# A gated attention block on one core: batches written out, side work respread, the fourth slot summed by TensorE

### Which function is being tuned?

```python
h = layernorm(x) * (1 + ca) + sa
q, k, v = h @ Wq, h @ Wk, h @ Wv
# a gate picks 2 of 4 routed experts for each token and head; rw holds the weights of all 6
qe, ke = expert projections of q and k, times mask       # mask = rw != 0
attn = softmax(qe @ ke.T / sqrt(32))                     # for each expert and head, 512 x 512
o = sum over experts of rw * (attn @ (v * mask))
x = x + ga * ((o * silu(h @ Wg)) @ Wo)
h = layernorm(x) * (1 + cb) + sb
x_q = ternary(h)                                         # +0.5 over 0.33, -0.5 under -0.33, else 0
x = x + gb * (x_q @ (ternary(W) + variation))
```

### Which lines change?

The loop over batches 1 to 6 is written out, so that every batch's waits are constants and no engine jumps. VectorE scales slot 3 in place, and TensorE transposes and sums four slots. The ternary moves from GpSimd (three instructions) to VectorE (two, with the factor -0.5 folded into the weights), the second norm from ScalarE to GpSimd. `hT` has two buffers, the rows of `x` for the next batch are loaded a batch earlier, and the side work, the norms and the routing (12 steps instead of 8) stand at other steps. The loads of queries for a head are issued at another place in the last two heads.

```diff
-FIRST_STATISTICS, FIRST_NORM = (1, 4), (2, 4)
-SECOND_STATISTICS, SECOND_NORM = (3, 5), (4, 2)
-LOGIT_EXP, ROUTING, ROUTING_STEPS, COUNTS = (5, 0), (5, 1), 8, (7, 2)
+FIRST_STATISTICS, FIRST_NORM, SECOND_STATISTICS = (0, 4), (1, 6), (3, 5)
+LOGIT_EXP, ROUTING, ROUTING_STEPS, TERNARY, COUNTS = (4, 3), (4, 4), 12, (6, 1), (7, 6)
...
 BESIDE = {
...
-    (1, 4): [("v", 3, 0)], (1, 5): [("PV", 3, -1)], (1, 6): [("vl", 0)], (1, 7): [("AT", 0, 0, 0)],
+    (1, 5): [("PV", 3, -1)], (1, 7): [("AT", 0, 0, 0), ("ao", 0, -1)],
...
-    (2, 4): [("ao", 0, -1)], (2, 6): [("ao", 1, -1)], (2, 7): [("AT", 1, 0, 0)],
...
+    (2, 4): [("ao", 1, -1)], (2, 5): [("vl", 0)], (2, 6): [("g", 0, 0)], (2, 7): [("AT", 1, 0, 0)],
...
-    (4, 3): [("AT", 2, 3, 0), ("hT", 1, 1)], (4, 4): [("q", 0, 1)], (4, 5): [("q", 1, 1)], (4, 6): [("h2T", 0, -1)],
-    (4, 7): [("AT", 3, 0, 0), ("lg", 1)],
-    (5, 0): [("AT", 3, 1, 0), ("h2T", 1, -1)], (5, 1): [("AT", 3, 2, 0)], (5, 2): [("qx", 7, 0)], (5, 3): [("AT", 3, 3, 0)],
-    (5, 5): [("PV", 1, 0)], (5, 6): [("ff", 0, -1)], (5, 7): [("AT", 4, 0, 0)],
...
-    (6, 5): [("ff", 1, -1)], (6, 6): [("k", 1, 1)], (6, 7): [("AT", 5, 0, 0)],
...
+    (5, 0): [("AT", 3, 1, 0), ("h2T", 0, -1)], (5, 1): [("AT", 3, 2, 0), ("h2T", 1, -1)], (5, 2): [("qx", 7, 0)],
...
+    (6, 4): [("k", 1, 1)], (6, 5): [("ff", 0, -1)], (6, 6): [("qx", 0, 1)], (6, 7): [("AT", 5, 0, 0)],
+    (7, 0): [("AT", 5, 1, 0)], (7, 1): [("AT", 5, 2, 0), ("ff", 1, -1)], (7, 2): [("qx", 1, 1)], (7, 3): [("AT", 5, 3, 0)],
...
-        hT = sb("hT", [P, KC, T])
+        hT = sb("hT", [P, 2, KC, T])
...
-        def iterations(eng, body):
-
-            body(-1, "pre")
-            body(0, "first")
-            with eng.Fori(1, NB - 1) as i:
-                body(i, "mid")
-            body(NB - 1, "last")
-            body(NB, "tail")
+        def iterations(body):
+
+            for i in range(-1, NB + 1):
+                body(i, kind_at(i))
...
-                        if (w, k) == (5, 1):
-                            taken(pool, i, kind, ("h2T", KC - 1, -1))
-                            pool.sem_inc(pool_passed, 1)
-                            nc.gpsimd.tensor_scalar(above, h2, TH_X, SC_X, ALU.is_gt, ALU.mult).then_inc(compared, 1)
-                        if (w, k) == (5, 2):
-                            nc.gpsimd.tensor_scalar(h2, h2, -TH_X, SC_X, ALU.is_lt, ALU.mult).then_inc(compared, 1)
-                        if (w, k) == (5, 3):
-                            pool.wait_ge(compared, i * 2)
-                            nc.gpsimd.tensor_tensor(h2, above, h2, ALU.subtract).then_inc(xq_ready, 1)
...
+                        if w == 4 and k < QT:
+                            pool.wait_ge(rstd_ready[1], i)
+                            last = nc.gpsimd.tensor_scalar(xh[:, k, :], xs[:, k, :], rstd[:, 1, k:k + 1],
+                                                           nbias[:, 1, k:k + 1], ALU.mult, ALU.add)
...
-                        if before and (w, j) == SECOND_NORM:
-                            normalise(i - 1, 1, xs, xh)
...
                 def mix(h, t):
 
-                    acc = probs[:, h % 2, t, 0, :]
-                    return nc.vector.scalar_tensor_tensor(acc, probs[:, h % 2, t, SUMS, :],
-                                                          coef[:, h % 2, t, SUMS:SLOTS], acc, ALU.mult, ALU.add)
+                    p = probs[:, h % 2, t, SUMS, :]
+                    return nc.vector.tensor_scalar(p, p, coef[:, h % 2, t, SUMS:SLOTS], None, ALU.mult)
...
+                def ternary():
+
+                    taken(dve, i, kind, ("h2T", KC - 1, -1))
+                    above = xh[:].rearrange("p t c -> p (t c)")
+                    h2 = h2T[:].rearrange("p k n -> p (k n)")
+                    link(nc.vector.tensor_scalar(above, h2, TH_X, None, ALU.is_gt))
+                    nc.vector.scalar_tensor_tensor(h2, h2, -TH_X, above, ALU.is_lt, ALU.subtract).then_inc(xq_ready, 1)
...
                         for k in range(QT):
-                            for s in range(SUMS):
+                            for s in range(SLOTS):
                                 last = mm(ps[:, P * k:P * (k + 1)], probs[:, n % 2, t, s, P * k:P * (k + 1)],
-                                          ident[:], s == 0, s == SUMS - 1, is_transpose=True)
+                                          ident[:], s == 0, s == SLOTS - 1, is_transpose=True)
```

More of the change, by code:

```diff
@@ L46 @@
 QG = H * R * D // P
-FIRST_STATISTICS, FIRST_NORM = (1, 4), (2, 4)
-SECOND_STATISTICS, SECOND_NORM = (3, 5), (4, 2)
-LOGIT_EXP, ROUTING, ROUTING_STEPS, COUNTS = (5, 0), (5, 1), 8, (7, 2)
+FIRST_STATISTICS, FIRST_NORM, SECOND_STATISTICS = (0, 4), (1, 6), (3, 5)
+LOGIT_EXP, ROUTING, ROUTING_STEPS, TERNARY, COUNTS = (4, 3), (4, 4), 12, (6, 1), (7, 6)
 PREPARES = ((2,), (3,), (4,), (5,), (6,), (7,), (H,), (H + 1,))
 DEPTH = 4
-TURNED_TAKEN, FOLD, FOLD_TAKEN = (5, 1), (5, 2), (5, 4)
+TURNED_TAKEN, FOLD, FOLD_TAKEN = (3, 6), (3, 6), (4, 4)
 ADDS = {3: 0, 5: 1, 6: 2, 7: 3}
@@ L131, in started @@
 def started(i, which):
[L133 to L136, removed]
+    return sum(sum(map(which, AUX[kind_at(k)])) for k in range(-1, i))
 def nth(i, kind, item, which):
@@ L145, in nth @@
     old = item[:-1] + (item[-1] + 1,)
-    kinds = {kind_at(i - 1)} if isinstance(i, int) else {"first", "mid"}
-    left = {sum(map(which, AUX[k][AUX[k].index(old) + 1:])) for k in kinds}
-    return started(i, which) + (-min(left))
+    a = AUX[kind_at(i - 1)]
+    return started(i, which) - sum(map(which, a[a.index(old) + 1:]))
 def latest(kind, *items):
@@ L318, in build @@
         summed = sem("summed")
-        compared = sem("compared")
         scores_full = sem("scores_full")
@@ L329, in build @@
         pool_chain = sem("pool_chain")
-        pool_passed = sem("pool_passed")
-        sp_passed = sem("sp_passed")
         FIRST_DMAS, LATER_DMAS = 4, 5
@@ L460, in body @@
                 for w in range(H):
-                    if w == 0 and kind != "pre" and after:
-                        aux_is_full(sp, i, kind, ("hT", KC - 1, 0))
-                        sp.dma_start(xn[:], rows_of(x, i + 1)).then_inc(x_for_norm, 16)
+                    if w == 4 and i + 2 < NB:
+                        aux_is_full(sp, i, kind, ("hT", KC - 1, 1))
+                        sp.dma_start(xn[:], rows_of(x, i + 2)).then_inc(x_for_norm, 16)
                     if w == 3 and before:
@@ L485, in body @@
                         sp.wait_ge(masks_stored, (i + 1) * 16 + 16)
-                        sp.sem_inc(sp_passed, 1)
                         load_for_masking(1, 0)
@@ L499, in body @@
                                 load_for_masking(rel, h)
-                    if w == 6 and after:
-                        continue
                     if w == H - 1 and after:
-                        taken(sp, i, kind, ("qx", 0, 1))
-                        load_queries(0)
                         load_fourfold(1, 2)
                         load_for_masking(1, 2)
+                    for rel, h in prepares(kind, w):
+                        taken(sp, i, kind, ("qx", h, rel))
+                        load_queries(h)
                     if w == H - 1 and before:
@@ L513, in body @@
                         load_gate(i, 0)
-                    for rel, h in prepares(kind, w):
-                        taken(sp, i, kind, ("qx", h, rel))
-                        load_queries(h)
                     if kind == "first" and w == 4:
                         sp.wait_ge(gates_stored, 16)
-            iterations(sp, body)
+            iterations(body)
             sp.wait_ge(out_stored, 16 * NB)
@@ L562, in mask_queries @@
                         nc.gpsimd.tensor_tensor(q4m[:, n, :], q4[:, a, :], M[:, a, n, :], ALU.mult).then_inc(q_masked, 1)
-                above = xh[:].rearrange("p t c -> p (t c)")
-                h2 = h2T[:].rearrange("p k n -> p (k n)")
                 def between(w, k):
@@ L573, in between @@
                     if after:
-                        if (w, k) == (2, 0):
+                        if (w, k) == (1, 0):
                             root(i + 1, 0)
+                        if (w, k) == (6, 3):
+                            mask_queries(1, 0)
                         if (w, k) == (6, 4):
                             low_of_k(0)
-                            mask_queries(1, 0)
                             low_of_k(1)
-                        if (w, k) == (7, 2):
+                        if (w, k) == (7, 0):
                             mask_queries(1, 1)
@@ L587, in between @@
                             nc.gpsimd.tensor_tensor(xs[:], xs[:], xh[:], ALU.add).then_inc(summed, 1)
-                        if (w, k) == (3, 4):
+                        if (w, k) == (4, 0):
                             root(i - 1, 1)
-                        if (w, k) == (5, 1):
-                            taken(pool, i, kind, ("h2T", KC - 1, -1))
-                            pool.sem_inc(pool_passed, 1)
```

(70 more changed lines are left out.)

### Where does the old version spend its time?

How to read it: one execution, slowest core, us unless ns; L and a number is a source line. 1 busy time by engine, 2 the same in 40 slices (tenths; PEclk the granted TensorE clock), 3 DMA queues, 4 the chain that set the end, 5 groups by cost and what they waited for, 6 DMA issues and landing times. The chain is left out here.

```text
span 1483.3 us, 25140 instructions
## 1 busy us (share of the span) xinstructions
PE 1264.8 (85%) x7040; PEld 799.5 (54%) x7040; DVE 1120.2 (76%) x1711; ACT 1008.5 (68%) x2676; POOL 873.8 (59%) x991
## 2 busy tenths in 40 slices
PE   4569989997899978997989978999779979999782
PEld 3335555654466554654556545665546545565552
DVE  0567888878698786887868886887868878878741
ACT  1267778775677866876767856778658776878540
POOL 0146556566766576656745657665756576657654
PEclk9688999998999999999999999999899999999996
DMA  5353326331543316333353315433164332633100
GB/s 140 107 150 84 102 67 164 95 101 44 144 115 98 97 47 170 103 83 79 83 149 100 102 45 148 112 97 95 44 161 110 85 86 69 169 92 82 48 15 18
DMA packets 99880, 144.72 MB, mean 98 GB/s; under 512 B 13064, under 2 KB 47752, under 8 KB 99728
## 3 DMA queue, kind: packets, MB, share of 16 engines
q1 hardware_dynamic: 99712, 142.86, 36.7%
q10 hardware_dynamic: 16, 0.02, 0.0%
HBM read 49.75 MB, written 9.19 MB: 40 GB/s over the span
## 5 line engine op out<-in xcount | busy, mean ns | idle before, releaser
L548 POOL TENSOR_SCALAR probs<-probs,coef 128x512 f32<-128x512 f32 x768 | 559.6, 748 | 433.9 <-DVE coef L898 432.6
L731 ACT ACTIVATE probs<-scores,nmax 128x512 f32<-128x512 f32 x1024 | 697.1, 695 | 170.4 <-DVE nmax L935 163.7
L935 DVE TENSOR_REDUCE nmax<-scores 128x2 f32<-128x1024 f32 x512 | 619.9, 1217 | 129.2 <-PE scores L1020 94.1
L1020 PE MATMUL scores<-keys,queries 128*128 128x512 f32 x1024 | 405.4, 480 | 62.5 <-ACT probs L731 51.6
L1020 PE MATMUL aux<-ident,probs 128*128 128x128 f32 x3072 | 399.9, 281 | 10.8 <-DVE probs L903 3.5
L1020 PEld LDWEIGHTS aux<-ident,probs 128*128 128x128 f32 x3072 | 345.5, 143 | 66.9 <-issue 49.8
L1020 PEld LDWEIGHTS scores<-keys,queries 128*128 128x128 f32 x1024 | 170.6, 197 | 198.9 <-issue 98.0
L903 DVE SCALAR_TENSOR_TENSOR probs<-probs,coef 128x512 f32<-128x512 f32 x256 | 257.7, 1007 | 9.4 <-POOL probs L548 9.4
L633 ACT ACTIVATE AT<-aux 128x512 f32<-128x512 f32 x256 | 155.3, 607 | 135.2 <-PE aux L1020 118.2
L731 ACT ACTIVATION_READ_ACCUMULATOR probs<-scores,nmax 128x1 f32 x1024 | 218.1, 213 | 0.0
L562 POOL TENSOR_TENSOR q4m<-q,M 128x512 f32<-128x512 f32 x128 | 156.9, 1245 | 80.3 <-DMA M<-mask_rows 80.0
(11 more groups left out here) (127 smaller groups left out, 1056.8 us busy)
## 6 DMA issues: line engine op xcount, KB each, us to landing
queries<-stage SPq DMA_DIRECT2D x512, 128.0 KB, 2.8
q<-q_rows SPq DMA_DIRECT2D x64, 256.0 KB
M<-mask_rows SPq DMA_DIRECT2D x128, 128.0 KB
keys<-kT SPq DMA_DIRECT2D x128, 128.0 KB, 2.7
xn<-x SPq DMA_DIRECT2D x8, 512.0 KB, 7.0
q_rows<-qT SPq DMA_DIRECT2D x8, 512.0 KB, 3.2
xs<-x SPq DMA_DIRECT2D x8, 512.0 KB, 10.3
out<-xh SPq DMA_DIRECT2D x8, 512.0 KB, 8.8
```

The costliest lines, as they stand in the source:

```text
L548: last = nc.gpsimd.tensor_scalar(e, e, coef[:, h % 2, t, s:s + 1], 1.0, ALU.mult, ALU.mult)
L731: e = nc.scalar.activation(probs[:, w % 2, t, s, :], tile[:, n, :], ACT.Exp, bias=nmax[:, w % 2, t, s:s + 1], accum_out=den[:, w % 2, t, s ...
L935: nc.vector.tensor_reduce(nmax[:, w % 2, t, s0:s0 + 2], tile[:], X, ALU.max, negate=True).then_inc(nmax_ready, 1)
L1020: return nc.tensor.matmul(out_, lhs, rhs, start=start, stop=stop, **kw)
```

### What were the times without the change?

| | before |
|---|---|
| median of 3 runs | 1484.65 us (1482.34 to 1494.64) |
| the profiled execution's own time | 1485.24 us |
| its span | 1483.3 us |
| mean granted TensorE clock | 0.941 |
| TensorE busy | 1264.8 us, 85% |
| VectorE busy | 1120.2 us, 76% |
| ScalarE busy | 1008.5 us, 68% |
| GpSimd busy | 873.8 us, 59% |

### Faster or slower?

Faster: a run takes 3.3% less time than it did.

The kernel after takes 1439.94 us in the median (1437.24 to 1441.04, 4 runs), against 1487.64 us for the kernel before: a ratio of 0.9674, with a 95% interval of 0.9627 to 0.9721. The profiled execution took 1441.04 us with a span of 1439.1 us; its mean granted clock is 0.967 (before 0.941).

What follows compares the result with a forecast made beforehand. TensorE was taken as the nearest bound in the steady batches. 112 - 51 - 13 - 25 - 7 - 28 = -12 us, with some 12 us more from register work, led to 1,460 us, range 1,415 to 1,508.

Steps and rivals of the forecast that it cites:

- other terms: Savings besides transposes and clock: ternary wait 51 us, loop's end 13, exponentials 25, tail 7, register work some 12.
- The added transposes: TensorE, 256 turned tiles: sixteen transposes instead of twelve, 0.44 us more each, 112 us added, almost all on the path.
- The wait for the ternary: TensorE, between second norm and product: a whole head put between takes off 7.3 us in each of seven batches, 51 us.
- The waits for exponentials: TensorE before scores, 43 us in all: lighter VectorE work and longer turns between scores take off over half, 25 us.
- The loop: Loop's end: constants for registers and no jump give some 13 us; register work leaving every engine's queue some 12 more.
- The clock: TensorE, no longer still for 7 us at once, holds about 0.98 instead of 0.96: 28 us of some 1,380 busy.
- The tail: Kernel's end: ternary's bare 3.64, 3.64 and 2.34 us become about 2.5 us with two VectorE instructions; 7 us go.

### Why was the prediction right, and where its terms were not?

**The main cause.** The kernel became faster, from 1487.6 to 1439.9 us, because TensorE, the nearest bound, lost 121 us of idle time (218.5 to 97.6 us of the profiled spans) while its work grew by only 77 us. The gain came from writing the batches out and from the new placing with the work moved beside it; the fourth slot's sum on TensorE is a cost. One part after the other: the kernel before with the loop written out alone took 1460.2 us, 29 us less; with all other changes added and the old sum kept, 1408.7 us, another 51.5 us less; with the fourth slot on TensorE as well, which is the kernel after, 31 us more. In the profiled spans the first step took away 21.7 us of idle time, the second 48.0 us and the third 51.2 us, but the third brought 104.3 us of transposes for it. The price of a step depends on the others: in the old placing the fourth slot cost 61 us (1521.4 against 1460.2 us).

**A part of the second step that is easily overlooked: which score tile a batch starts with.** A batch has 64 score tiles, which use three PSUM tiles in turn. The kernel before counts anew in each batch, so the last score tile of one batch and the first of the next use the same PSUM tile; the kernel after counts on:

```diff
-                            m = w * STEPS + j
+                            m = i * TILES + w * STEPS + j
...
-                            elif before:
-                                old = max(n for n in range(TILES) if n % RING == m)
-                                pe.wait_ge(exp_done, i * TILES + (old + 1 - TILES))
```

With the loop written out alone, TensorE waits 2.12 us for the exponentials of that tile at the start of each of seven batches, 14.8 us in all. In the new kernel, with three slots as with four, it waits for nothing there. The start of the seventh batch, with the loop written out and in the kernel after:

```profile
1072.98 1.14 PE L1016 MATMUL scores<-keys,queries 128*128 128x512 f32 x2 [2.12 <-ACT probs L727]
```

```profile
1061.92 0.71 PE L1002 MATMUL scores<-keys,queries 128*128 128x512 f32 x2
```

What this counting gives by itself was not tried.

**Direction and bound: right.** The forecast of 1,460 us named TensorE as the bound, with 20 us idle in 171 us, and work traded against waits there. After the change it is idle 3 us in 171. The measured time lies in the range of 1,415 to 1,508 us, and the gain of 47.7 us is about twice the forecast one. Set beside the two profiled spans, the forecast's 112 us of transposes were 102.7 us, its 28 us of clock 26.0 us, and its other terms, 108 us together, 120.9 us of idle time. Most of the difference lies in idle time, and some of these sizes came out by other causes than the forecast's.

**The added transposes: right as work, mis-sized as a price.** Forecast were 112 us "almost all on the path". TensorE's transposes did grow by 102.7 us. But with the old sum alone put back into the kernel after, the kernel took only 31 us less. The two profiled spans say where the rest was: 104.3 us more transposes, 51.2 us less idle, 19.5 us less for all the same other work, which makes 33.6 us, the difference of the spans. With three slots TensorE stood idle for 148.8 us, 47.0 us of it waiting for ScalarE to empty the bank of a turned tile; with four slots this wait is 15.2 us. So a good part of the added transposes fell into gaps. The forecast did take 25 us of waits and 28 us of clock off in other terms, but the wait for the bank, 6.4 us in the kernel before, stood in none. "Almost all on the path" is the step that failed most.

**The wait for the ternary: mechanism right, its worth alone smaller.** Forecast were 51 us for 7.3 us in each of seven batches. With the loop written out and only the product that waits for the ternary moved four steps later, the seven waits vanished from the trace, and the time fell by 28.5 us. TensorE's waits for exponentials before scores rose from 40.1 to 65.6 us in exchange: TensorE came sooner to score tiles that ScalarE had not yet read. In the whole change this did not happen, as those waits fell too. So here the wait gave its length less what the next wait took over.

**The waits for exponentials: taken off more than forecast, and by more causes.** 25 us of 51.6 were forecast to go, by lighter VectorE work and longer turns between scores; 44.7 went. They are 40.1 us with the loop written out, 29.3 us with four slots in the old placing, 16.0 us in the new kernel with three slots, 6.9 us with four. Without the 14.8 us at the starts of batches, which the first two have and the last two have not, they are 25.3, 14.5, 16.0 and 6.9 us. So with the fourth slot 9 to 11 us went, with the placing 8 to 9 us, and with the score tiles counted on the 14.8 us at the starts. Which of the many moved items did the placing's part was not tried.

**The loop: the sum about right, its working not.** 13 us for its end and 12 us for register work were forecast, 29 us measured. The 13 us were scaled up from 7.4 us of TensorE's waits in four batches. But these are two waits at the starts of batches, and the list of the whole kernel has no more of that name than these 7.4 us; at the other five starts TensorE waited for exponentials, as told above. All seven starts together had 19.9 us of waits in the kernel before and still 14.8 us with the loop written out: 5 us less. Of the 23.8 us between the two profiled spans 18.0 lie between the first and the last scores, and 5.7 ahead of the first scores, before any turn of the loop: 4.3 of these are a shorter wait for the load of a weight (12.9 us instead of 17.2), a wait that comes out differently in each trace with the old start (13.2 and 15.8 us in the other two). How the rest divides between jump and registers was not tried. The Trainium skill ("Advanced Engine Details and Errata", Control Flow Timing) gives about 51 ns for a branch and 108 ns for compare-and-branch; six turns at these figures would be an estimated 1 us. The trace has 3.0 us a turn, so the branch instruction itself is the small part.

**The clock: right in size, in part by another cause.** 28 us were forecast for a TensorE that no longer stops for 7 us. TensorE's work other than the transposes of `probs`, which is the same in both kernels, now takes 838.9 us instead of 864.9, 26 us less. But with the ternary's waits inside the batches taken away alone it fell by 12.0 us only (868.3 to 856.3 us, mean granted clock 0.940 to 0.959), and with the fourth slot alone added in the old placing, all those waits still there, by 22.4 us (868.3 to 845.9 us, 0.940 to 0.956). In the new kernel the fourth slot accounts for 19.5 of the 26 us. The size came out right because the added transposes fill TensorE's gaps, which the forecast had not counted on; that is luck. The windows view of the kernel before around one wait for the ternary, from 692.6 to 700 us (length, busy us of PE, PEld, DVE, ACT, POOL, granted clock, DMA share, GB/s), shows how the clock was lost:

```profile
680.00:692.60 12.60, 12.46 (x72) 6.17 (x70) 10.59 (x22) 9.32 (x25) 8.68 (x8) 1.00 0.39 99
692.60:700.00 7.40, 0.08 (x2) 0.04 (x1) 7.05 (x10) 3.48 (x11) 7.31 (x6) 0.84 0.04 11
700.00:703.20 3.20, 3.20 (x9) 2.58 (x9) 0.39 (x1) 0.12 (x2) 2.28 (x3) 0.50 0.00 0
703.20:707.00 3.80, 3.80 (x24) 2.72 (x23) 3.03 (x8) 0.61 (x2) 0.00 (x0) 0.84 0.19 40
```

After the standstill the granted clock is 0.50, which is 1.2 GHz, in the row in which the product runs; in the last row its mean is 0.84, between that level and 2.4 GHz. The Trainium skill ("TensorE: Matmul & The Clock Gate", Part 1) has the same two levels and says that idleness throttles and work releases; this trace agrees, with 521 ns for a mean matmul of the feed-forward products before and 386 ns after (both from 684 to 1026 us).

**The tail: right by itself, offset ahead of it.** 7 us were forecast for the ternary. From the end of the second norm to the end it is 8.1 us less, but from the last scores to that norm it is 5.1 us more, so the tail gained 3.0 us. The two new VectorE instructions of the ternary take 0.69 and 1.23 us. Ahead of the norm, VectorE scales the last head's fourth slot only behind a product for the gate (L943), which waits for ScalarE, and all 64 transposes of that head then stand bare for 8.86 us:

```profile
1388.72 0.69 DVE L943 SCALAR_TENSOR_TENSOR gT<-gT,aux 128x512 f32<-128x512 f32 x1 [5.54 <-ACT gT L669]
1389.33 2.99 DVE L877 TENSOR_SCALAR probs<-probs,coef 128x512 f32<-128x512 f32 x4
```

In the kernel before only the last 12 transposes stood behind the scaling there, for 1.5 us. The other order was not tried.

**Not foreseen: the start.** The first scores come 11.8 us later (80.3 us instead of 68.5). The four profiles with the old start have them at 62.8 to 68.5 us, the two with the new one at 78.9 and 80.3 us. The timeline of the kernel after (start us, us, engine, line, operation, output and input, count, idle before and releaser) shows the last link:

```profile
75.75 0.60 ACT L682 ACTIVATE stage<-aux 128x512 fp32r<-128x512 f32 x1 [8.73 <-DMA queries<-stage]
76.38 0.69 DVE L958 TENSOR_TENSOR stage<-aux,stage 128x512 fp32r<-128x512 f32 x1 [8.63 <-ACT stage L682]
...
76.98 0.67 DVE L754 TENSOR_SCALAR probs<-scores 8x512 f32<-8x512 f32 x1
...
79.59 0.68 DVE L758 TENSOR_TENSOR probs<-probs 8x512 f32<-8x512 f32 x1
...
80.33 2.07 PE L1002 MATMUL scores<-keys,queries 128*128 128x512 f32 x4 [8.14 <-DVE probs L758]
```

VectorE does the gates (L754 to L758), for which the first scores wait, only behind the second head's queries, which wait for a transfer. In the kernel before the gates began at 61.47 us, ahead of those queries, and the first scores at 68.54 us:

```profile
61.47 0.68 DVE L782 TENSOR_SCALAR probs<-scores 8x512 f32<-8x512 f32 x1
...
68.54 2.05 PE L1020 MATMUL scores<-keys,queries 128*128 128x512 f32 x4 [2.54 <-DMA queries<-stage]
69.13 0.69 DVE L975 TENSOR_TENSOR stage<-aux,stage 128x512 fp32r<-128x512 f32 x1 [2.24 <-ACT stage L708]
```

The other half of the delay is there earlier: the one-hot transposes, behind the routing, begin at 53.68 us instead of 47.23. This is read from the traces; the gates put ahead of the second queries were not tried.

### What carries over to other kernels?

Keep books on the bounding engine: its own work, the same work at a lower clock, and idle time. Work that is added to it where it stands idle anyway can cost less than its length (here 31 us of 104), and a wait that is taken from it can give less (here 28.5 of 51 us), since the next wait takes a part over. Where buffers are used in turn, count on across the borders of batches: started anew, 64 score tiles on three buffers cost a wait of 2.12 us at each border. When a change has several parts, undo each alone: here the whole was 3.3% faster while one of its parts cost 2%; and the same part cost 61 us in one placing and 31 us in the other.

### What did the runs show of the hardware?

VectorE's in-place scale of 128x512 fp32 took 479 ns in the median and 664 ns in the mean, up to 2148 ns. The timeline of the kernel after has the longest one beside a two-input instruction of GpSimd:

```profile
1371.72 2.15 DVE L877 TENSOR_SCALAR probs<-probs,coef 128x512 f32<-128x512 f32 x1
...
1378.69 0.48 DVE L877 TENSOR_SCALAR probs<-probs,coef 128x512 f32<-128x512 f32 x1
```

```profile
1371.20 2.39 POOL L576 TENSOR_TENSOR xh<-xs,xh 128x1024 f32<-128x1024 f32 x1
```

At 1378.69 us, when GpSimd stands idle, it takes 0.48 us; during GpSimd's addition, 2.15 us. It is not the additions alone: of all 256 of these instructions, the 102 with GpSimd idle beside them take 469 to 481 ns, the 85 beside GpSimd's own scaling, which has one input, 751 ns in the mean, and the 69 beside an instruction of two inputs 834 ns. The Trainium skill ("GPSIMD Engine Reference", 1. Specifications) says that GpSimd shares its SBUF interfaces with VectorE, with contention for VectorE instructions in a two-port mode or with two SBUF inputs; this trace agrees that VectorE is slower beside GpSimd's work, and no run here shows the mode of this instruction. GpSimd's work was not taken away in a run, and VectorE is not the bound here.
